# LoRA weight update as four 32-row products at four partition blocks, and the first FFN's norm of the own rows in column halves

**Profiler page.** One profiled execution on the slowest core, in us unless ns is written; L12 is line 12 of the kernel. 1 busy time (PEld: TensorE's weight loads), 2 busy tenths in 40 slices (PEclk: granted clock), 3 DMA queues, 4 the chain that ended last, 5 costly groups with the idle time before them and its releaser, 6 DMA issues.

```text
span 150.3 us, 2584 instructions; the slowest of 8 cores (149.5 to 150.3 us)
## 1 busy us (share of the span) xinstructions
PE 145.1 (97%) x716; PEld 107.8 (72%) x716; DVE 101.7 (68%) x322; ACT 98.3 (65%) x345; POOL 81.7 (54%) x83
## 2 busy tenths in 40 slices
PE   7999979999999999999999999999999999999992
PEld 7744336668578678957877887689768987776971
DVE  2375776354989598597969927991898497257832
ACT  3165232579966976997696779677967788763130
POOL 3033300363677785877777666665677568576100
PEclk9999999999999999999999999999999999999999
DMA  4999999488970595198079629304300520000002
GB/s 106 225 183 227 295 356 349 198 222 288 282 322 7 198 297 207 35 338 323 9 218 225 259 96 301 161 4 140 144 0 0 185 98 0 0 0 2 4 0 70
DMA packets 4958, 23.96 MB, mean 159 GB/s; under 512 B 560, under 2 KB 816, under 8 KB 2896
## 3 DMA queue, kind: packets, MB, share of 16 engines
q1 hardware_dynamic: 4896, 23.66, 50.5%
q10 hardware_dynamic: 48, 0.13, 0.3%
HBM read 23.53 MB, written 0.26 MB: 158 GB/s over the span
## 4 chain that ended last, share of the span: by engine, by line
PE 91%; DVE 5%; issue 1%; ACT 1%; POOL 0%; DVEq 0%; POOLq 0%
PE bank L342 18%; PE bank L327 17%; PE bank L444 5%; PE bank L483 5%; PE bank L410 5%; PE bank L479 5%; PE bank L363 4%; PE bank L365 4%; PE bank L295 4%; PE bank L469 3%; PE bank L306 3%; PE bank L524 2%; PE bank L283 2%; PE bank L392 2%; PE bank L417 2%; PE bank L459 1%
## 5 line engine op out<-in xcount | busy, mean ns | idle before, releaser
L1017 POOL TENSOR_TENSOR wo_lo<-wo_raw,wo_hi 128x512 fp32r<-128x512 f32 x32 | 40.4, 1276 | 11.8 <-ACT wo_hi L556 11.6
L327 PE MATMUL bank<-wq_raw,xT 128*128 128x512 f32 x64 | 30.2, 596 | 0.2
L342 PE MATMUL bank<-wkv_raw,xT 128*128 128x256 f32 x128 | 30.1, 379 | 0.0
L342 PEld LDWEIGHTS bank<-wkv_raw,xT 128*128 128x128 f32 x128 | 23.5, 190 | 3.2 <-issue 0.5
L556 ACT ACTIVATE wo_hi<-wo_raw 128x512 fp32r<-128x512 f32 x32 | 20.3, 639 | 0.0
L907 DVE CUSTOM_DVE_ANT_0 sc<-bank,cst 128x128 f32<-128x128 f32 x32 | 7.4, 287 | 18.0 <-PE bank L410 18.0
L995 POOL TENSOR_TENSOR rc_q<-rc_q,rs_q 128x512 f32<-128x512 f32 x8 | 12.9, 1607 | 11.6 <-DVE rs_q L825 11.6
L327 PEld LDWEIGHTS bank<-wq_raw,xT 128*128 128x128 f32 x64 | 11.0, 190 | 8.9 <-issue 8.5
L692 ACT ACTIVATE sc<-sc,scmin 128x128 f32<-128x128 f32 x32 | 12.5, 403 | 1.7 <-DVE scmin L907 1.7
L363 PE MATMUL bank<-wo_hi,o_r 128*128 128x512 f32 x28 | 13.5, 483 | 0.0
L604 ACT ACTIVATE es_q<-bank,nmax_q 128x128 f32<-128x128 f32 x32 | 11.3, 370 | 1.3 <-DVE rs_q L825 1.3
(11 more groups left out here) (125 smaller groups left out, 323.3 us busy)
## 6 DMA issues: line engine op xcount, KB each, us to landing
wq_raw<-wq_dram SPq DMA_DIRECT2D x8, 1024.0 KB, 10.3
wo_raw<-wo_dram SPq DMA_DIRECT2D x8, 1024.0 KB, 6.7
wkv_raw<-wkv_dram SPq DMA_DIRECT2D x8, 512.0 KB, 7.8
effT<-fwT_dram SPq DMA_DIRECT2D x4, 256.0 KB, 6.4
cst<-consts_dram SPq DMA_DIRECT2D x1, 512.0 KB, 15.1
x_ident<-x_own_dram SPq DMA_DIRECT2D x1, 320.0 KB, 4.4
x_ident<-x_past_dram SPq DMA_DIRECT2D x1, 256.0 KB, 7.4
mT<-mag_dram SPq DMA_DIRECT2D x1, 256.0 KB, 9.7
```

The source lines that it names most:

```text
L327: mm = pe.matmul(q_bank[:, :], xT[:, k, OWN, :], wq_raw[u % QBUF][:, k, :], start=first, stop=last)
L342: mm = pe.matmul(kv_made_in[:, t, :, :], xT[:, k, t, :], wkv_raw[u % KVBUF][:, k, :], start=k == 0, stop=k == KT - 1)
L1017: pool.tensor_tensor(wo_lo[g % OBUF][:, h, :], wo_raw[g % 2][:, h, :], wo_hi[g % OBUF][:, h, :].bitcast(F32), ALU.subtract).then_inc(wo_lo ...
```

**Starting point.**

| | us |
|---|---|
| time, median of 3 runs | 152.99 (152.44 to 153.82) |
| profiled execution, its time | 152.39 |
| profiled execution, its span | 150.3 (cores 149.5 to 150.3) |
| TensorE busy | 145.1 (97% of the span) |
| VectorE, ScalarE, GpSimd busy | 101.7, 98.3, 81.7 |
| share of the chain that ended last | PE 91%, DVE 5%, ACT 1% |
| first product with `wq_raw` starts at | 20.65 |

**Reference program.**

```python
x = x + 0.5 * ffn(layernorm(x)); x = x + attn(layernorm(x)); x = x + 0.5 * ffn(layernorm(x))   # x: 4 x 256 x 512

def ffn(x, W, lora_A, lora_B, magnitude):      # W 512x512, A 32x512, B 512x32
    base = jnp.einsum('bsi,oi->bso', x, W)
    lora = jnp.einsum('bsr,or->bso', jnp.einsum('bsi,ri->bsr', x, lora_A), lora_B)
    eff_W = W + lora_B @ lora_A
    column_norm = jnp.sqrt(jnp.sum(eff_W * eff_W, axis=1))
    return (base + lora) / column_norm[None, None, :] * magnitude[None, None, :]

def attn(x, Wq, Wk, Wv, Wo):                   # 32 heads of 128, 8 key/value heads
    q, k, v = x @ Wq, x @ Wk, x @ Wv
    o_lin = gated_linear_attention(softmax(q), softmax(k), v, log_sigmoid(k) / 16)
    y = sliding_window_attention(rope(q), rope(k), v)       # window of 64
    return (0.5 * y + 0.5 * o_lin).astype(bf16).astype(f32) @ Wo
```

**Change tried.** The LoRA operands arrive in two transfers. `lora_a` is laid out by the host as 128 x 128: four blocks of 32 partitions, each the operand of one part. `lora_b` (32 x 512) is loaded into the first block and copied to the other three (two copies on ScalarE, one on GpSimd), in place of the zero fill. The four products then use 32 partitions each, at four partition blocks, and all stand ahead of the transposes of the own rows. The fourth part of `effT`, its squares, the sum of squares, Ln, Exp, the scaling of the own rows and their statistics are done in two halves of 256 columns; the sum of squares accumulates two products in PSUM for each half. On TensorE the fourth FFN part of the own rows moves ahead of the transposes of PAST. On ScalarE the copy of the transposed own rows moves ahead of the squares.

```diff
-        sum_bank = state_bank
+        sum_bank = (state_bank, score_bank)
...
-                        pe.wait_ge(eff_made, k + 1)
+                        pe.wait_ge(eff_made, k + 1 + k // (KT - 1))
                     mm = pe.matmul(ffn_bank[t][:, :], xT[:, k, t, :], effT[:, k, :], start=k == 0, stop=k == KT - 1)
...
-            def sum_squares():
-
-                pe.wait_ge(squares_added, 1)
-                pe.matmul(sum_bank[:, :], ones[:, :], effsq[0], start=True, stop=True).then_inc(norm_summed, 1)
+            def sum_first_squares():
+
+                pe.wait_ge(two_added, 1)
+                pe.wait_ge(eff_made, 2)
+                for half in range(2):
+                    cols = slice(half * HID // 2, (half + 1) * HID // 2)
+                    pe.matmul(sum_bank[half][:, cols], ones[:, :], effsq[0][:, cols], start=True, stop=False)
+
+            def sum_last_squares(half):
+
+                cols = slice(half * HID // 2, (half + 1) * HID // 2)
+                pe.wait_ge(squares_added, half + 1)
+                pe.matmul(sum_bank[half][:, cols], ones[:, :], effsq[2][:, cols], start=False, stop=True)\
+                  .then_inc(norm_summed, 1)
 
...
-            pe.wait_ge(lora_in, 16)
-            pe.wait_ge(lora_padded, 2)
+            pe.wait_ge(lora_in, 32)
+            pe.wait_ge(lora_spread, 3)
             for k in range(KT):
-                if k == KT // 2:
-                    pe.wait_ge(x_in[OWN], 16)
-                    turn_norm(0, OWN)
-                pe.matmul(lora_bank[k][:, :], lora_sb[:, 0, k * P:(k + 1) * P], lora_sb[:, 1, :], start=True, stop=True)\
+                block_k = slice(k * R, (k + 1) * R)
+                pe.matmul(lora_bank[k][:, :], lora_a[block_k, :], lora_b[block_k, :], start=True, stop=True)\
                   .then_inc(lora_made, 1)
+            pe.wait_ge(x_in[OWN], 16)
+            turn_norm(0, OWN)
             ffn(0, OWN, (0, 1, 2))
+            sum_first_squares()
+            ffn(0, OWN, (3,))
             turn_norm(0, PAST)
-            sum_squares()
-            ffn(0, OWN, (3,))
+            for half in range(2):
+                sum_last_squares(half)
             ffn(0, PAST)
...
-            act.dma_start(lora_sb[0:R, :, :], lora).then_inc(lora_in, 16)
+            act.dma_start(lora_b[0:R, :], lora_b_in).then_inc(lora_in, 16)
+            act.dma_start(lora_a[:, :], lora_a_in).then_inc(lora_in, 16)
             act.preload_act_table_set("natural_log_exp_and_others")
+            act.wait_ge(lora_in, 32)
+            for k in (1, 2):
+                act.activation(lora_b[k * R:(k + 1) * R, :], lora_b[0:R, :], ACT.Copy).then_inc(lora_spread, 1)
             find_rstd(0, OWN)
             for k in range(KT):
-                if k == KT // 2:
+                if k == 0:
                     copy_norm(0, OWN)
                 if k == KT - 1:
                     find_rstd(0, PAST)
+                    continue
                 act.wait_ge(eff_made, k + 1)
                 act.activation(effsq[k], effT[:, k, :], ACT.Square).then_inc(squared, 1)
+            for half in range(2):
+                cols = slice(half * HID // 2, (half + 1) * HID // 2)
+                act.wait_ge(eff_made, KT + half)
+                act.activation(effsq[KT - 1][:, cols], effT[:, KT - 1, cols], ACT.Square).then_inc(squared, 1)
             copy_norm(0, PAST)
-            act.wait_ge(norm_summed, 1)
-            act.activation(inv_norm, sum_bank[:, :], ACT.Ln, scale=4.0).then_inc(log_made, 1)
-            act.wait_ge(log_made, 1)
-            act.activation(inv_norm, inv_norm, ACT.Exp, scale=-0.5).then_inc(inverted, 1)
+            for half in range(2):
+                cols = slice(half * HID // 2, (half + 1) * HID // 2)
+                act.wait_ge(norm_summed, half + 1)
+                act.activation(inv_norm[:, cols], sum_bank[half][:, cols], ACT.Ln, scale=4.0).then_inc(log_made, 1)
+                act.wait_ge(log_made, half + 1)
+                act.activation(inv_norm[:, cols], inv_norm[:, cols], ACT.Exp, scale=-0.5).then_inc(inverted, 1)
...
-                dve.wait_ge(inverted, 1)
-                dve.tensor_tensor(y, y, inv_norm, ALU.mult).then_inc(ffn_scaled, 1)
-                dve.wait_ge(ffn_scaled, 1)
-                dve.tensor_tensor(x[:, OWN, :], y, x[:, OWN, :], ALU.add).then_inc(ffn_added, 1)
+                for half in range(2):
+                    cols = slice(half * HID // 2, (half + 1) * HID // 2)
+                    dve.wait_ge(inverted, half + 1)
+                    dve.tensor_tensor(y[:, cols], y[:, cols], inv_norm[:, cols], ALU.mult).then_inc(ffn_scaled, 1)
+                    dve.wait_ge(ffn_scaled, half + 1)
+                    dve.tensor_tensor(x[:, OWN, cols], y[:, cols], x[:, OWN, cols], ALU.add).then_inc(ffn_added, 1)
+
+            def own_statistics():
+
+                for half in range(2):
+                    cols = slice(half * HID // 2, (half + 1) * HID // 2)
+                    dve.wait_ge(ffn_added, half + 1)
+                    dve.bn_stats(half_stat[:, half, :], x[:, OWN, cols]).then_inc(stats_made[1], 1)
+                dve.wait_ge(stats_made[1], 2)
+                dve.bn_aggr(meanvar[:, OWN, :], half_stat[:, :, :]).then_inc(aggregated[1], 1)
...
+            def make_last_eff():
+
+                dve.wait_ge(fw_in[KT - 1], 16)
+                dve.wait_ge(lora_made, KT)
+                for half in range(2):
+                    cols = slice(half * HID // 2, (half + 1) * HID // 2)
+                    dve.tensor_tensor(effT[:, KT - 1, cols], lora_bank[KT - 1][:, cols], effT[:, KT - 1, cols], ALU.add)\
+                       .then_inc(eff_made, 1)
+
             def add_squares():
 
-                dve.wait_ge(three_added, 2)
-                dve.wait_ge(squared, KT)
-                dve.tensor_tensor(effsq[0], effsq[0], effsq[3], ALU.add).then_inc(squares_added, 1)
-
-            dve.memset(lora_sb[R:2 * R, :, :], 0.0).then_inc(lora_padded, 1)
+                for half in range(2):
+                    cols = slice(half * HID // 2, (half + 1) * HID // 2)
+                    dve.wait_ge(squared, KT + half)
+                    dve.tensor_tensor(effsq[2][:, cols], effsq[2][:, cols], effsq[3][:, cols], ALU.add)\
+                       .then_inc(squares_added, 1)
...
-            make_eff(3)
+            make_last_eff()
             normalise(0, PAST)
             add_squares()
             weigh_ffn_own()
             add_ffn_own()
-            statistics(1, OWN)
+            own_statistics()
             normalise(1, OWN)
...
-            pool.memset(lora_sb[2 * R:P, :, :], 0.0).then_inc(lora_padded, 1)
+            pool.wait_ge(lora_in, 32)
+            pool.tensor_copy(lora_b[3 * R:4 * R, :], lora_b[0:R, :]).then_inc(lora_spread, 1)
+            pool.wait_ge(lora_spread, 3)
...
-            for k in (1, 2):
-                pool.wait_ge(squared, k + 1)
-                if k == 2:
-                    pool.wait_ge(three_added, 1)
-                pool.tensor_tensor(effsq[0], effsq[0], effsq[k], ALU.add).then_inc(three_added, 1)
+            pool.wait_ge(squared, 2)
+            pool.tensor_tensor(effsq[0], effsq[0], effsq[1], ALU.add).then_inc(two_added, 1)
             pool.wait_ge(mag_in, 16)
-            pool.wait_ge(inverted, 1)
+            pool.wait_ge(inverted, 2)
...
-        "lora": np.stack([np.asarray(L0_ffn_lora_A), np.asarray(L0_ffn_lora_B).T], axis=1),
+        "lora_a": np.asarray(L0_ffn_lora_A).reshape(R, KT, P).transpose(1, 0, 2).reshape(P, P),
+        "lora_b": np.asarray(L0_ffn_lora_B).T,
```

More of the change, by code:

```diff
@@ L69, with layer_program @@
 WARM_UP = 11
-def layer_program(nc, x_past, x_own, wq, wkv, wo, fwT, lora, mag, consts, out):
+def layer_program(nc, x_past, x_own, wq, wkv, wo, fwT, lora_a_in, lora_b_in, mag, consts, out):
     ctx = ExitStack()
@@ L86, in layer_program @@
         effT = sb("effT", [P, KT, HID])
-        lora_sb = sb("lora_sb", [P, 2, HID])
+        lora_a = sb("lora_a", [P, P])
+        lora_b = sb("lora_b", [P, HID])
         out_sb = sb("out_sb", [P, HID])
@@ L98, in layer_program @@
         rstd = sb("rstd", [P, HALVES])
+        half_stat = sb("half_stat", [P, 2, 6])
         wq_raw = [sb(f"wq_raw{i}", [P, KT, QW]) for i in range(QBUF)]
@@ L167, in layer_program @@
             sem("tables_in"), sem("lora_in"), sem("mag_in"), sems("fw_in", KT))
-        lora_padded, squares_added, eps_set, eff_scaled, out_copied = (
-            sem(s) for s in ("lora_padded", "squares_added", "eps_set", "eff_scaled", "out_copied"))
+        lora_spread, squares_added, eps_set, eff_scaled, out_copied = (
+            sem(s) for s in ("lora_spread", "squares_added", "eps_set", "eff_scaled", "out_copied"))
         eff_summed, col_summed, eff_centred = sem("eff_summed"), sem("col_summed"), sem("eff_centred")
-        three_added = sem("three_added")
+        two_added = sem("two_added")
         x_summed, out_half_made = sem("x_summed"), sem("out_half_made")
@@ L318, in project_q @@
```

(12 more changed lines are left out.)

**After the run.** New time over old: 1.031, so slower.

The changed kernel takes 157.55 us (median of 6 runs, 156.62 to 158.45), the kernel before 152.72 us beside it: a ratio of 1.031, 95% interval 1.025 to 1.037. It is 3% slower.

The account below looks back on a forecast made before the run. TensorE, busy 97% of the span, was taken as the bound, so changes before the first wq_raw product reach the end. Own statistics about 0.4 us earlier gave 153.0 - 0.4 = 152.6 us, range 151.5 to 153.9.

Parts of the forecast that it names:

- LoRA starts near 6.3 us: Start of the first stage: load lands at 4.64 us, two loads and two ScalarE copies follow; first LoRA product 6.3, not 6.07.
- TensorE's clock: Warm-up products ran at half the later pace; if the clock rises later, FFN parts cost up to 2.6 us more.
- the way to slower: TensorE idles while lora_b is spread and again before the FFN: 155.2 us; slower by over 1% had chance 0.13.
- Five pass times for the four products: LoRA products on TensorE: five pass times instead of eight, about 2.3 us instead of 4.03, done at 8.6.
- order of passes: LoRA products: two passes each, in program order; only passes on different partition blocks can overlap, giving five pass times, not eight.
- side sum for no overlap at all: If the four LoRA products do not overlap at all, the own statistics end about 0.9 us later than before.
- FFN and square sums, then four half steps and VectorE by halves: FFN starts at 9.7 us, three parts 2.6; half steps of 0.36 end at 16.55, VectorE halves of 0.37 near 18.25.
- 0.4 us gained: Own statistics done near 18.25 us, about 0.4 us earlier than before, taking 153.0 us to 152.6.
- What is gained or lost at the start reaches the end: Any gain or loss before the first product with wq_raw (20.65 us) should reach the end almost whole.

**Why the prediction was wrong.**

It forecast 152.6 us, no change beyond 1%, from a chain of steps up to the own statistics. The kernel took 157.55.

**The main cause** is the LoRA part. It lets TensorE idle 1.6 to 3.1 us between the warm-up products and the LoRA products, and seven of eight cores then ran the first FFN parts at half pace: 4.95 to 5.49 us for three parts, against 2.84 us on the one core at full pace, which started LoRA just as late. On five of the seven the clock had risen during the warm-up products and fell again at 7.5 to 9.2 us; on two it had not risen before the idle time and rose at 17.2 and 17.3 us. The core at full pace had a span of 150.7 us, the others 153.5 to 155.2. With TensorE kept busy by nine more warm-up products and nothing else changed, every core of the profiled execution ran the parts in 2.84 us and the loss fell from 3.1% to 1.1%. With the LoRA part alone in the old kernel the loss was 2.9%; with the column halves and the new order of the norm alone it was 0.5%. That LoRA starts late and that TensorE slows are two costs of one wait; on the slowest core of the changed kernel, against the core at full pace, LoRA lost 0.95 us, the transposes 0.42, the three FFN parts 2.65, the first square sums 0.16, together 4.18 of the 4.48 us by which its first product with `wq_raw` came later.

Point by point:

- **LoRA starts near 6.3 us**, 0.2 us later than before. This is the step that failed first. It took the landing of the old single load (4.64 us) for both new ones. The second load, `lora_a`, landed at 6.2 to 6.8 us, and the two copies after it took 1.28 us as forecast; LoRA began at 7.7 to 8.3 us. The old wait was hidden behind the warm-up products, the new one stands behind their end.
- **TensorE's clock.** The prediction named the way to slower (idle while `lora_b` is spread, the clock lower, 155.2 us) and gave slower by over 1% a chance of 0.13. Two terms were wrong: the chance, as a start at 6.3 leaves an idle time of only 0.2 us; and the size, 2.6 us, which counted the FFN parts alone. These did lose 2.65 us on the slowest core; LoRA, the transposes and the square sums brought the loss of pace to 4.18. Its condition, a clock that rises later, is what two cores show; on the slowest the clock had risen and fell again. There TensorE had worked from 1.0 to 5.2 us and then idled; the granted clock fell to 0.50, the lower of its two levels (1.2 and 2.4 GHz), at 7.5 us, still in the idle time, and rose to 1.00 at 17.8. The Trainium skill's page "TensorE: Matmul & The Clock Gate" (Part 1, "What's actually happening") says that the clock follows how busy TensorE has lately been, and names two states of it, half rate and full; this case's traces agree, with 5.49 against 2.84 us for the same three parts.
- **Five pass times for the four products**, about 2.3 us, a float32 product being two passes. Too many. On cores at full pace the four took 1.14 us, where two of the old ones took 1.72, so four 3.44: they overlap about 3.0 times. The prediction's order of passes, in which only neighbours overlap, is not what runs. The Trainium skill's page "TensorE: Matmul & The Clock Gate" ("Why this matters for your kernels") gives 3.07 times for four products of 32 rows and 512 columns, and the trace agrees. The saving was real and was lost in the wait for its operands. The prediction's side sum for no overlap at all (0.9 us later) does not follow from its own terms: 4.03 us in place of 2.3 would put the statistics 1.3 us later than before. As the products did overlap, nothing hangs on it.
- **FFN and square sums, then four half steps and VectorE by halves.** The order of the chain held. From the first FFN part to the end of the own statistics 8.55 us were forecast; the core at full pace took 9.06. The three FFN parts took 2.84 us for 2.6, and the tail behind the transposes of PAST 4.05 for 3.75 (an exponential of 256 columns 0.42 for 0.36, half steps on VectorE up to 0.45 with the handover for 0.37).
- **0.4 us gained**, from faster LoRA products and the norm in halves. With the halves and the new order alone the kernel was 0.5% slower. On a core of that run with the old LoRA start, TensorE's part of the stage ended 0.6 us earlier and the tail behind it was 0.9 us longer: the copy of PAST, the logarithm and the exponential came to lie on the chain, where the old order hid them beside TensorE's last steps. The span of that core, 150.2 us, was level with the old kernel's 149.5 to 150.3. The four longest spans of that run, 150.9 to 151.9 us, stand on the cores on which TensorE waited 0.3 to 1.4 us near 38 us for a load of `wq_raw`, a wait that no core of the old kernel shows. Something of the size of the gain shows only where LoRA was early: with `lora_b` loaded whole, so that no copy was waited for, four cores started LoRA at 6.2 to 6.9 us, ran it and the FFN parts at full pace and had spans of 149.2 to 149.6 us, at or under the middle of the old kernel's 149.0 to 150.5. The other four had later loads, lost their pace, and set the time at 157.17 us.
- **What is gained or lost at the start reaches the end.** This held: 5.27 us later at the first product with `wq_raw`, 4.9 us in the span. The difference came back behind that product, which was followed by 129.3 us on the slowest core and by 129.7 before.

Open: why the second of two loads of 64 KB takes 4.2 to 5.6 us. Issuing `lora_a` first made `lora_b` the late one, and moved the start of LoRA by half a microsecond only. Of two cores with the same idle time (1.89 and 1.90 us) one lost its pace and the other did not: on the first the clock had risen at 5.8 us, before the idle time, and fell at 9.2; on the other it rose at 6.7 us, in the idle time, and stayed. That goes with the outcome; no run varied it by itself. Open too is what delayed the load of `wq_raw` with the halves.

**What to carry to other kernels.**

A wait of TensorE near the start can be paid twice: once as delay (2.2 us here), once as half pace for what follows, and the second price (4.2 us here) can be larger than the first. Price an operand's new route (each load's landing and each copy) against the end of what hides it today, and fill the rest with products that hurt nobody: nine more warm-up products took two of three per cent back. With eight cores the slowest sets the time, so a start that lies on the edge is a loss even where half of the cores gain.

**What the runs showed of the hardware.**

- Four float32 products of 32 rows at four partition blocks, each into its own bank, took 1.14 us at full pace and 2.09 us at half, against 3.44 us for four of 128 rows.
- The profile's granted clock reads 1.00 up to the first change that a core's trace holds, whatever the pace. On cores 1 and 6 of the changed kernel that first change is a rise at 17.3 and 17.2 us; ahead of it the profile shows 1.00, with three FFN parts in 5.48 and 5.49 us. On the slowest core of the old kernel it shows 1.00 over the warm-up products too, which ran at half the later pace. The durations of the records show the pace.
- The fall of the clock and the idle time did not end together. In the changed kernel it fell at 7.5 us on the slowest core, where LoRA began at 8.27; on core 2 LoRA still ran at full pace (1.14 us) after 1.89 us of idleness, the clock fell at 9.2 us, and the FFN parts ran at half. In the profiled executions of all kernels here, the cores that idled 1.3 us or less before LoRA ran the FFN parts at full pace; idle times of 1.6 to 2.8 us went either way.
